# Scores one iteration ahead in the first attention, and the last group's router work spread over its gate and up chunks

### Which function is being tuned?

```python
h = _L0_tok_ref(x, ...)                       # top 87 of 125 tokens, gathered from x
h = h + _L0_attn_ref(_layernorm(h), ...)      # softmax(q k^T * SCALE) v, then w_out, b_out
h = h + _L0_ffn_ref(_layernorm(h), ...)
# in _L0_ffn_ref
routing_probs = sigmoid(x @ router_w + routing_bias)
scores, indices = top_k(routing_probs, 2)
scores = scores / scores.sum(-1)
combine_w = (one_hot(indices, 3) * scores[..., None]).sum(-2)
out = shared(x) + sum_e combine_w[..., e] * (silu(x @ gate_e) * (x @ up_e)) @ down_e
```

### What does the change do?

In the first attention the scores alternate between banks 0, 1 and banks 5, 6, and those of iteration k+1 are computed in iteration k, behind its second transpose (iteration 1's at the head of iteration 0, ahead of the token selection). The row minimum of k+1 goes between the two normalisations of iteration k. Five warming matmuls of each iteration become three. For the last group, the router's dots (three a tile), its logits, exponential, probabilities and share move from the end of the last attention and the head of the next step into iterations 1 to 5 of the step without attention; GpSimd picks the experts behind eight low parts there, in place of three, and forms the combining weights behind ten, in place of seven.

```diff
+        def score_bank(g, k):
+            return GU0 + 1 if g.reg is None and g.off == 0 and k % 2 else 0
...
             def scores(g, k):
                 copied(pe, g, NV + 2 * k + 1)
+                bk = score_bank(g, k)
                 if k == 0:
                     wait(pe, S["yev_d"], g + -1, 2, 1)
+                elif g.reg is None and g.off == 0:
+                    copied(pe, g, NPR - 1)
+                    pe.wait_ge(S["sexp"], 2 * HU * (k - 1)) if k > 1 else None
                 else:
                     wait(pe, S["sexp"], g, HU * UNITS, 2 * HU * k)
...
-                        last = mm(ps[0:KEEP, odd, cols], qk[rows, k, cols], qk[rows, OC + k, cols], start=True, stop=True)
+                        last = mm(ps[0:KEEP, bk + odd, cols], qk[rows, k, cols], qk[rows, OC + k, cols], start=True, stop=True)
...
             def step(g, ffn, nxt, nxt2, attn=True):          # TensorE
                 for k in range(PH + 1):
-                    if attn and 0 < k < PH:
+                    if attn and ffn and 0 < k < PH:
                         scores(g, k)
+                    if attn and not ffn and k == 0:
+                        scores(g, 1)
                     if nxt and k == 0:
                         select(g + 1)
...
                         transpose_p(g, 2 * k - 1)
+                    if attn and not ffn and 0 < k < PH - 1:
+                        scores(g, k + 1)
                     if attn and not ffn and k >= 1:
-                        keep_warm(5)
+                        keep_warm(3)
...
                         tanh_gate(g + -1, 2 * k + 1)         # ScalarE
+                    if not attn and k == 4:
+                        router_exp(g + -1)
...
-                if attn:
+                if attn and nxt:
                     router_exp(g)
...
                 combine(g + -1, 11)                          # VectorE, last_attention
-                for t in range(NT):
-                    router_dots(g, t)
-                router_logits(g)
...
-                    if attn and k < PH:                      # VectorE, step
+                    if attn and k < PH and (ffn or k == 0):
                         row_max(g, k)
...
-                    if k == (1 if attn else 0) and (g.reg is not None or g.off > 0):
+                    if attn and k == 1 and (g.reg is not None or g.off > 0):
                         router_probs(g + -1)
                     if ffn and k < PH:
                         gated(g + -1, 2 * k)
                     if ffn and k < PH:
                         hidden(g + -1, 2 * k)
-                    if k == 3 and (g.reg is not None or g.off > 0):
+                    if attn and k == 3 and (g.reg is not None or g.off > 0):
+                        router_share(g + -1)
+                    if not attn and 1 <= k <= 3:
+                        router_dots(g + -1, k - 1)
+                    if not attn and k == 3:
+                        router_logits(g + -1)
+                    if not attn and k == 4:
+                        router_probs(g + -1)
+                    if not attn and k == 5:
                         router_share(g + -1)
...
+                    if attn and not ffn and k < PH - 1:
+                        row_max(g, k + 1)
                     if attn and k < PH:
                         normalise_weights(g, 2 * k + 1)
...
-                    for c in range(3):                       # GpSimd
+                    for c in range(3 if attn else 8):
                         low_hidden(g + -1, c)
                     router_pick(g + -1)
-                    for c in range(3, 7):
+                    for c in range(3 if attn else 8, 7 if attn else 10):
                         low_hidden(g + -1, c)
                     router_weights(g + -1)
```

More of the change, by code:

```diff
@@ L671, in exponentials @@
                 for b in range(GB):
-                    af(p[:, u % 2, b, :], ps[0:KEEP, u % 2, b * KEEP:(b + 1) * KEEP], ACT.Exp, scale=-1.0,
+                    af(p[:, u % 2, b, :], ps[0:KEEP, score_bank(g, u // 2) + u % 2, b * KEEP:(b + 1) * KEEP], ACT.Exp, scale=-1.0,
                        bias=nmx[:, u // 2 % 2, u % 2, b:b + 1], accum_out=psum[:, u % 4, b:b + 1]).then_inc(S["sexp"], 1)
@@ L917, in row_max @@
                     wait(dve, S["sexp"], g, HU * UNITS, 2 * HU * (k - 1))
-                v.tensor_reduce(nmx[:, k % 2, :, :], ps[0:KEEP, 0:2, 0:HU * KEEP].rearrange("q o (a m) -> q o a m", a=HU),
+                bk = score_bank(g, k)
+                v.tensor_reduce(nmx[:, k % 2, :, :], ps[0:KEEP, bk:bk + 2, 0:HU * KEEP].rearrange("q o (a m) -> q o a m", a=HU),
                                 AX_X, ALU.min).then_inc(S["snmx"], 1)
@@ L1302, in step @@
                 if ffn:
-                    for c in range(7, HC - 1):
+                    for c in range(7 if attn else 10, HC - 1):
                         low_hidden(g + -1, c)
```

### What did one profiled run look like?

One profiled execution on the slowest core, in us unless ns is written; L12 is line 12 of the kernel. 1 busy time (PEld: TensorE's weight loads), 2 busy tenths in 40 slices (PEclk: granted clock), 3 DMA queues, 4 the chain that ended last, 5 costly groups with the idle time before them and its releaser, 6 DMA issues.

```text
span 2168.4 us, 60171 instructions
## 1 busy us (share of the span) xinstructions
PE 2133.9 (98%) x18714; PEld 2035.9 (94%) x18714; DVE 1807.3 (83%) x5498; ACT 1347.9 (62%) x5245; POOL 778.3 (36%) x1178
## 2 busy tenths in 40 slices
PE   6999999999999999999999999999999999999998
PEld 6899999999999999999999999999999999999998
DVE  6788888888888888888888888888888888888876
ACT  5666755566755567655667555666556676556672
POOL 3233333243433343332434333433333333324323
PEclk8999999999999999999999999999999999999999
DMA  7100111100111101111001111011110011110000
GB/s 197 32 24 21 37 37 37 32 17 25 37 37 37 32 6 36 37 37 32 21 21 37 37 37 32 16 26 37 37 34 25 17 34 37 37 32 22 14 26 11
DMA packets 61086, 72.39 MB, mean 33 GB/s; under 512 B 14661, under 2 KB 47161, under 8 KB 61041
## 3 DMA queue, kind: packets, MB, share of 16 engines
q1 hardware_dynamic: 51537, 63.10, 10.8%
q0 software_dynamic: 8928, 8.42, 1.7%
q10 hardware_dynamic: 576, 0.30, 0.1%
HBM read 28.89 MB, written 8.55 MB: 17 GB/s over the span
## 4 chain that ended last, share of the span: by engine, by line
PE 95%; DVE 1%; ACT 1%; issue 1%; DMA 1%; POOL 0%; ACTq 0%; POOLq 0%; DVEq 0%
PE ps L515 28%; PE ps L533 15%; PE ps L443 14%; PE ps L446 8%; PE ps L466 7%; PE ps L474 7%; PE ps L491 7%; PE ps L550 5%; PE ps L551 2%; PE ps L406 2%; PE ps L388 1%; ACT p L672 1%; PE ps L398 0%; DMA h<-in_x_dram,idx 0%; DMA score<-in_L_tok_b_dram 0%
## 5 line engine op out<-in xcount | busy, mean ns | idle before, releaser
L1274 POOL TENSOR_TENSOR h_lo<-th,h_hi 128x348 fp32r<-128x348 f32 x384 | 356.0, 945 | 460.0 <-ACT h_hi L691 459.0
L515 PE MATMUL ps<-yT,w_hi 128*128 128x348 f32 x1536 | 495.7, 323 | 0.0
L672 ACT ACTIVATE p<-ps,nmx 87x87 f32<-87x87 f32 x1536 | 489.4, 337 | 7.5 <-DVE nmx L918 6.1
L515 PE MATMUL ps<-yT,w_rest 128*128 128x348 f32 x1536 | 369.8, 322 | 0.0
L533 PE MATMUL ps<-w_down,h_hi 128*116 128x384 f32 x1152 | 329.4, 351 | 0.0
L672 ACT ACTIVATION_READ_ACCUMULATOR p<-ps,nmx 87x1 f32 x1536 | 322.3, 210 | 0.0
L515 PEld LDWEIGHTS ps<-yT,w_hi 128*128 128x128 f32 x1536 | 291.8, 190 | 0.0
L515 PE MATMUL ps<-yT,w_lo 128*128 128x348 f32 x768 | 277.2, 361 | 8.8 <-DVE th L940 7.5
L1213 POOL DMA_INDIRECT h<-in_x_dram,idx x93 | 122.7, 1319 | 416.2 <-issue 390.1
L515 PEld LDWEIGHTS ps<-yT,w_rest 128*128 128x128 f32 x1536 | 269.8, 189 | 0.0
L660 ACT ACTIVATE qk<-ps 128x348 f32<-128x348 f32 x288 | 132.6, 460 | 183.7 <-PE ps L443 183.6
(11 more groups left out here) (145 smaller groups left out, 4904.0 us busy)
## 6 DMA issues: line engine op xcount, KB each, us to landing
v<-vt SPq DMA_DIRECT2D x64, 240.0 KB
xt<-in_x_dram SPq DMA_DIRECT2D x32, 336.0 KB
v<-vt SPq DMA_DIRECT2D x64, 144.0 KB
out_dram<-acc SPq DMA_DIRECT2D x31, 252.0 KB
v<-vt SPq DMA_DIRECT2D x64, 48.0 KB
v<-vt SPq DMA_DIRECT2D x64, 39.0 KB
v<-vt SPq DMA_DIRECT2D x64, 30.0 KB
h<-in_x_dram,idx POOLq DMA_INDIRECT x93, 4.0
```

The costliest lines, as they stand in the source:

```text
L515: last = mm(dst, w[:, c0:c0 + 128], yT[:, xk, :], start=(k == 0), stop=(k == 4))
L672: af(p[:, u % 2, b, :], ps[0:KEEP, u % 2, b * KEEP:(b + 1) * KEEP], ACT.Exp, scale=-1.0, bias=nmx[:, u // 2 % 2, u % 2, b:b + 1], accum_ou ...
L1274: q.tensor_tensor(h_lo[:, c, :], th[:, c % 4, :], h_hi[:, c, :].bitcast(F32), ALU.subtract).then_inc(S["h_los"], 1)
```

### How long did it take before?

| what | value |
|---|---|
| profiled execution | 2170.2 us, span 2168.4 us |
| busy PE, DVE, ACT, POOL | 98%, 83%, 62%, 36% of the span |
| chain that ended last | PE 95%, DVE 1%, ACT 1%, DMA 1% |
| granted TensorE clock, 44 to 50, 50 to 56, 56 to 82 us | 0.93, 0.50, 1.00 |
| TensorE busy, 44 to 50, 50 to 56 us | 3.13 and 6.00 of 6 us |
| granted TensorE clock, 2124 to 2130, 2130 to 2136, 2136 to 2142, 2142 to 2168 us | 1.00, 0.89, 0.54, 1.00 |
| TensorE busy, 2124 to 2130, 2130 to 2136, 2136 to 2142 us | 4.72, 2.81 and 6.00 of 6 us |
| VectorE busy, 62 to 68, 68 to 74 us | 4.92 and 5.89 of 6 us |
| gating, hidden operation on VectorE (L934, L940), last 45 us | 517 ns each |

### What happened to the run time?

The edit hardly moved the run time (-0.2%).

| | before | changed |
|---|---|---|
| median of 20 runs | 2170.12 us (2165.77 to 2172.55) | 2165.15 us (2162.88 to 2168.47) |
| profiled execution, its span | 2170.2 us, 2168.4 us | 2166.0 us, 2164.2 us |
| busy PE, DVE, ACT, POOL | 98%, 83%, 62%, 36% | 99%, 84%, 62%, 36% |

The ratio is 0.998, with a 95% interval of 0.9974 to 0.9986: 4.97 us less in the medians, and 3.0 to 5.6 us by the interval.

The account below looks back on a forecast made before the run. The prediction took TensorE, 98% busy, as the bound, with gains at the kernel's two ends: 5.6 us freed less 1.6 given back, net 4 us at the tail, plus 1.3 in the first attention, 5.3 less: 2164 us, range 2160 to 2168.

Parts of the forecast that it names:

- The wait and the clock behind it: Last group: TensorE's 3.2 us wait for the first hidden chunk and 2.45 us of slower matmuls go, about 5.6 us free.
- VectorE has room for the dots: Last group's expert chunks: VectorE's work, about 2.1 us of each 3.3 us of TensorE, leaves room for 1.4 us of dots.
- What comes back: Last group's end: combining weights come 2 to 3 us after the first down results; 1.6 us given back.
- late combining weights: Last group's end: with four banks, down chunk 4 waits for combine 1; 1.6 us given back, 4 us in the worst case.
- The attention: First attention: scores (0.8 us) leave a 4.8 us loop over five iterations; 1.3 us of gain, including fewer warming matmuls.
- a second fall of the clock: First attention: TensorE idles awaiting the gather and the clock halves again; with 4 us of down-chunk stalls, 2170 us, no change.
- The gather as the hold on the third iteration: First attention: index moves from 46.57 to about 48 us, gather lands 1.4 us later, next normalisation still near 59.6 us.

### Why was the prediction right, and where its terms were off?

The main cause. The kernel became 4.97 us faster (ratio 0.998, 0.9974 to 0.9986) because the router's work no longer stands ahead of the last group's first gating. With that part alone the kernel took 0.9976 of the time before (0.9967 to 0.9985), and with the attention's part alone 0.9992 (0.9983 to 1.0001). In the last group, from its first expert matmul to the end, the trace shows 39.08 us before and 34.11 after. The traces with one part alone show 34.13 us with the router's and 39.39 us with the attention's.

1. *The wait and the clock behind it; predicted to free 5.6 us.* Right, and slightly more: the expert chunks fell from 25.32 to 19.42 us, 5.90 less. Before, TensorE waited 3.2 us for VectorE, and the granted clock, 1.00 ahead of the wait, was 0.54 (mostly the lower level, 1.2 GHz) in the 6 us behind it. That the lowered clock came from the wait, and not from late hidden chunks, was shown by filling the wait in the kernel before with 12 matmuls that nothing reads: the third chunk started as late as before (6.63 us), but the next 100 matmuls took 16.37 us in place of 18.85. So about 2.5 of the 5.90 us was the clock, and 3.4 the late chunk itself. By the Trainium skill (TensorE: Matmul & The Clock Gate, What's actually happening) the array's clock is gated by recent activity, lower after idling and full when busy. These traces agree, with 0.54 after the wait and 1.00 with the wait filled.

2. *VectorE has room for the dots; predicted no new wait in the expert chunks.* Right. The 120 matmuls of these chunks took 19.42 us without a wait, although VectorE was busy for 5.38 of 6 us in the middle of them. Three dots took 0.9 us, where 1.4 had been allowed.

3. *What comes back; predicted 1.6 us.* The mechanism that was named exists, but in the changed kernel another wait came first, and the size was too large: 0.93 us (13.76 us before, 14.69 after, from the first down product to the end). The prediction had late combining weights hold back the fifth down product. The weights were late, complete 3.2 us after the first down product had started where before they were 4.1 us ahead of it, but the fifth down product did not wait in the changed kernel. What came first was VectorE's order: it stood 1.9 us before the reciprocal of the weights' sum, ahead of the last gating, and TensorE waited 0.65 us for the last hidden chunk. With the reciprocal moved behind that chunk, the wait for the combined result appeared in its place (0.43 us), and the stretch stayed at 14.54 us. Only when the weights were formed directly behind the pick too did it fall to 13.80 us. So the first wait came from the place of the reciprocal in VectorE's program, the second from the two low parts of hidden chunks ahead of the weights on GpSimd, and removing the first uncovers the second. The program holds back VectorE's first combined result until the weights are there, although the first three results are the shared expert's, which use no weights; moving that wait to the fourth result was not tried.

4. *The attention; predicted 1.3 us.* Not confirmed and not refuted. With the attention's part alone the median was 1.1 us lower, inside the noise (3.7 us less to 0.2 us more by the interval). In the first pair of traces the attention, from the first group's last copied projection to its first output product, fell from 35.87 to 33.96 us. But the same attention program takes different times from one execution to the next. Three traces with the old one show 35.87, 36.62 and 37.75 us, at mean granted clocks of 0.90, 0.91 and 0.86; four with the new one show 33.96, 37.32, 35.20 and 36.20 us, at 0.90, 0.79, 0.76 and 0.81. The means, 36.75 and 35.67, differ by 1.1 us, less than either set spans. (A fifth trace, with the token selection put back ahead of the second scores, shows 33.34 us at 0.85.) That half clock took back what the scores ahead save is argued from these clocks and not shown. What the clock fell short of full, as (1 - clock) times the length, is 3.3 to 5.3 us in the old attention and 3.4 to 8.4 in the new; the change also took two of seven warming matmuls from every iteration, and whether that is why was not tried. The prediction named a second fall of the clock only as the way to no change; it happened (0.72 from 62 to 68 us, after 0.76 from 50 to 56), but it did not take the last group's gain.

5. *The gather as the hold on the third iteration; predicted to land 1.4 us later, and the third iteration's first normalisation to come as before.* Right in part. Times here count from the last copied projection. The index of the tokens to gather came 1.75 us later (2.02 in place of 0.27), and VectorE waited 3.4 us for the gathered tokens in place of 0.7. But their statistics started at 11.1 us in place of 10.2, 0.9 us later and not 1.4, and even that is not shown to be the change's: two other traces of the old attention have 10.6 and 11.3 us. The normalisation did not stay in place: it came at 12.5 to 12.7 us in four traces of the new attention and at 13.2 to 13.9 in three of the old. With the selection put ahead of the scores, it came at 12.04 us in the one trace taken.

Sum: 4.0 us predicted for the last group and 4.97 measured there; 1.3 us for the attention, not resolved; together 5.3 us predicted and 4.97 in the medians. That these two last agree so closely is partly luck: the last group gave more than predicted, and the attention's part is not shown.

### To carry to other kernels

A wait of the busiest engine can be paid twice, once as itself and once as matmuls at half clock behind it (3.4 and 2.5 us here); so look at the granted clock in the window behind a wait before pricing it. When work is moved out of a wait, follow its results to their last reader: here the choice of experts, complete 8.0 us ahead of the first down product before, was complete 1.3 us behind its start in the changed kernel, and two waits stood one behind the other, of which TensorE showed only the first. Where one program's stretch varies by 2 us between executions, a gain of 1 us there needs several traces of either kernel, not one pair.

### What did the hardware show that was not expected?

The clock can stay low for long in a stretch of small matmuls. With the attention's part alone the granted clock was 0.50 from 72 us on past the attention's end, through windows in which the records have TensorE busy for 3.00 of 3 us; in the changed kernel with only the reciprocal of the weights' sum moved, it was 0.50 in the first attention from 50 to 62 us, with TensorE busy for 12.00 of 12. The Trainium skill (TensorE: Matmul & The Clock Gate, What's actually happening) has a busy array at full clock. These two traces differ from that: the records call it busy and the clock stays low, so busy time in a record does not tell which clock comes next.

From the second step to the thirtieth, steps repeat to 0.05 us (65.61 to 65.66 us) but for two of them, in all eight traces the same two: the eleventh took 67.7 to 69.5 us and the twenty-second 67.4 to 71.0. In the kernel before, the second issue of the eleventh step's gather came 3.56 us after the engine's last work, where the step before shows 0.31:

```profile
698.33 1.27 POOL L1213 DMA_INDIRECT h<-in_x_dram,idx  x1 [0.31 <-issue]
```

```profile
767.23 1.29 POOL L1213 DMA_INDIRECT h<-in_x_dram,idx  x1 [3.56 <-issue]
```

VectorE then waited 2.5 us for the tokens, and TensorE 2.2 us for a hidden chunk. GpSimd issues 93 gathers in an execution, three a step, and in all eight traces the late ones are the same two, the 35th and the 69th, 34 apart and behind 3.2 to 3.8 us of idle time, whatever the kernel. No part of the change touches this, and the lengths of these two steps are part of why executions of one kernel differ by several us. What holds the issue up there, and whether it goes with the count of gathers or with the time, was not tried.
